# Attention scores on one-head 32-row tiles, with the maxima subtracted by an extra TensorE product

### What is the reference?

```python
q = (xn @ wq).reshape(B, S, H, hd)
k = (xn @ wk).reshape(B, S, H, hd)
v = (xn @ wv).reshape(B, S, H, hd)
att = jnp.einsum('bqhd,bkhd->bhqk', q, k) / np.float32(np.sqrt(hd))
p = jax.nn.softmax(att, axis=-1)
o = jnp.einsum('bhqk,bkhd->bqhd', p, v).reshape(B, S, D) @ wo + x
```

### Which lines change?

Each head gets a tile of 32 contraction rows of its own (4 elements x 6 terms, the rest zero), so the masked copies of the queries and the ones in the keys go. The score products read 32 rows in place of 128. The maxima stay in a tile `mT` (two of them), two tiles' worth at a time, not four. A further product `b_less`, with weights of -1 and 0 (`take`), accumulates their negative onto the scores one step after `b_half` has filled the bank. The transposed maxima go through the second pass's ring of banks. The second pass runs four slots behind, not eight, and the preparation of a unit has eight steps, not nine.

```diff
-TROWS = AE * QUADS
-QROWS = TERMS * TROWS
+TROWS = ROWS // AE
-MT = TILES // 2
+MT = 2
+RING = 3
-LEAD = 8
+LEAD = 4
-PREP_SLOTS = 9
-OWN_AT = 2
-MAX_AT = [MT * (g + 1) + 1 for g in range(MAXIMA)]
+PREP_SLOTS = 8
+MAX_AT, MAX_STEP = [MT * (g + 1) + 1 for g in range(MAXIMA)], 1
...
+def ring():
+
+    place = {}
+    for i in range(SLOTS + LEAD):
+        for f in range(QUADS):
+            if i >= LEAD:
+                place["exp", i - LEAD, f] = len(place)
+            if i in MAX_AT and f == MAX_STEP:
+                place["max", MAX_AT.index(i)] = len(place)
+    return place
...
-                            sp.dma_start(dst[t * TROWS:(t + 1) * TROWS], part_a[:, i, q]).then_inc(a_stacked[i], 16)
-
-            def spread_max(g):
-
-                u, s, t = where(g * MT)
-                sp.wait_ge(mT_done, g + 1)
-                sp.sem_inc(sp_seen, 1)
-                for j in range(QUADS):
-                    r = QROWS + PARTS * j
-                    sp.dma_start(q_rows[u][r:r + PARTS, j, t:t + MT, s * L:(s + 1) * L],
-                                 mT[j * PARTS * MT:(j + 1) * PARTS * MT]).then_inc(m_in, 16)
+                            sp.dma_start(dst[t::TROWS], part_a[:, i, q]).then_inc(a_stacked[i], 16)
...
-                m = nc.tensor.matmul(A_BANK[(a * QUADS + j) % 3][:, i * L:(i + 1) * L], q_rows[u][:, j, t, q0:q0 + P],
-                                     k_rows[u][:, t, s * L:(s + 1) * L], start=True, stop=True)
+                m = nc.tensor.matmul(A_BANK[(a * QUADS + j) % 3][:, i * L:(i + 1) * L],
+                                     q_rows[u][rows_of(j), t, q0:q0 + P], k_rows[u][rows_of(j), t, s * L:(s + 1) * L],
+                                     start=True, stop=True)
...
             def b_ready(T, f):
-                n = T * QUADS + f
-                if f == 0 and T % MT == 0:
-                    pe.wait_ge(m_in, (T // MT + 1) * (16 * QUADS))
-                if n >= 3:
-                    pe.wait_ge(b_exp, n - 2)
+                e = place["exp", T, f]
+                if e >= RING:
+                    pe.wait_ge(b_taken, e - RING + 1)
 
             def b_half(T, f, i):
 
                 u, s, t = where(T)
-                n, j = T * QUADS + f, b_head(f)
+                j = b_head(f)
                 k0 = s * L + i * P
-                m = nc.tensor.matmul(B_BANK[n % 3][:, i * L:(i + 1) * L], k_rows[u][:, t, k0:k0 + P],
-                                     q_rows[u][:, j, t, s * L:(s + 1) * L], start=True, stop=True)
+                nc.tensor.matmul(B_BANK[place["exp", T, f] % RING][:, i * L:(i + 1) * L],
+                                 k_rows[u][rows_of(j), t, k0:k0 + P], q_rows[u][rows_of(j), t, s * L:(s + 1) * L],
+                                 start=(i == 0), stop=False, skip_group_check=True)
+
+            def b_less(T, f, i):
+
+                j = b_head(f)
+                if f == 0 and i == 0 and T % MT == 0:
+                    if T == 0:
+                        pe.wait_ge(take_set, 1)
+                    pe.wait_ge(b_taken, place["max", T // MT] + 1)
+                m = nc.tensor.matmul(B_BANK[place["exp", T, f] % RING][:, i * L:(i + 1) * L],
+                                     take[rows_of(j), T % MT], mT[T // MT % 2][rows_of(j)],
+                                     start=False, stop=True, skip_group_check=True)
                 if i == 1:
                     m.then_inc(b_mm, 1)
...
                 for f in range(QUADS):
 
-                    halves = []
-                    if 0 <= T < SLOTS:
-                        b_ready(T, f)
-                        halves.append((b_half, T))
+                    ahead = T * QUADS + f + 1
+                    if 0 <= ahead < SLOTS * QUADS:
+                        b_ready(ahead // QUADS, ahead % QUADS)
                     if i < SLOTS:
                         a_ready(i, f)
-                        halves.append((a_half, i))
                     for half in range(2):
-                        for fill, tile in halves:
-                            fill(tile, f, half)
+                        if 0 <= ahead < SLOTS * QUADS:
+                            b_half(ahead // QUADS, ahead % QUADS, half)
+                        if i < SLOTS:
+                            a_half(i, f, half)
+                        if 0 <= T < SLOTS:
+                            b_less(T, f, half)
+                    if i in MAX_AT and f == MAX_STEP:
+                        turn_max(MAX_AT.index(i))
...
-                if k == 8:
-                    dve.wait_ge(a_stacked[0], (u + 1) * (16 * TERMS))
-                    for j in range(QUADS):
-                        own_rows(u, 0, j)
-
-            def own_rows(u, s, j):
-
-                of_seq = slice(s * L, (s + 1) * L)
-                nc.vector.tensor_scalar(q_rows[u][:, j, :, of_seq], q_dense[:, :, of_seq], w["quad"][:, j:j + 1], None,
-                                        ALU.mult).then_inc(q_by_dve, 1)
```

More of the change, by code:

```diff
@@ L126 @@
 FOURTH = [("a_wqk", (2, P)), ("a_wv", (D,)), ("a_wo", (D,)), ("a_ln", (2,)), ("a_w1", (FFN,)),
-          ("a_w2", (NF, D)), ("a_b1", (NF,)), ("a_b2", (D,)), ("quad", (QUADS,))]
+          ("a_w2", (NF, D)), ("a_b1", (NF,)), ("a_b2", (D,)), ("take", (MT,))]
 def size(shape):
@@ L210, in build @@
         called, v_mean = sb("called", [P, 1]), sb("v_mean", [P, LAYERS * RH])
-        minus_one, zero = sb("minus_one", [P, 2, QUADS, MT]), sb("zero", [P, 2, QUADS, MT])
         x1 = two("x1", [P, NC, D])
@@ L224, in build @@
         mx = [sb(f"mx{h}", [P, 2, TILES, QUADS]) for h in range(OURS)]
-        m_neg, m_left = sb("m_neg", [P, 2, QUADS, MT]), sb("m_left", [P, 2, QUADS, MT])
+        m_left = sb("m_left", [P, 2, QUADS, MT])
         m_part = sb("m_part", [P, 2, P], BF16)
-        mT = sb("mT", [P, L], BF16)
+        mT = two("mT", [P, L], BF16)
+        take = sb("take", [P, MT, P], BF16)
         def attention_operands(u):
-            return (sb(f"q_rows{u}", [P, QUADS, TILES, UNIT], BF16), sb(f"k_rows{u}", [P, TILES, UNIT], BF16),
+            return (sb(f"q_rows{u}", [P, TILES, UNIT], BF16), sb(f"k_rows{u}", [P, TILES, UNIT], BF16),
                     sb(f"v_ones{u}", [P, NC, AH, VW]))
         operands = [attention_operands(0)]
-        q_dense = sb("q_dense", [P, TILES, UNIT], BF16)
         with ExitStack() as rs:
@@ L307, in build @@
         a_stacked = sems("aq_stacked ak_stacked")
[L308 to L312, removed]
+        av_mm, av_ready = sems("av_mm av_ready")
+        a_mm, a_max, b_mm, b_taken, apv_mm, pv_out, sums_moved, pv_moved, pv_rest = sems(
+            "a_mm a_max b_mm b_taken apv_mm pv_out sums_moved pv_moved pv_rest")
+        m_part0, m_left_done, m_part1, m_part2, m_turn, take_set = sems(
+            "m_part0 m_left_done m_part1 m_part2 m_turn take_set")
         sums_inv, att_done, ao_mm, o_done, o_turn, oT_done = sems("sums_inv att_done ao_mm o_done o_turn oT_done")
@@ L326, in build @@
         A_BANK, PV_BANK = bank[0:3], bank[3]
-        B_BANK, SHARED = bank[4:7], bank[7]
+        B_BANK, SHARED = bank[4:4 + RING], bank[7]
+        place = ring()
         EXPERT_BANK = [(bank[0], bank[1]), (bank[2], bank[4]), (bank[5], bank[6]), (bank[1], bank[2])]
@@ L374, in stack_terms @@
             def stack_terms(u, i):
-                part_of, dst, seen = (Q_PART, K_PART)[i], (q_dense, k_rows[u])[i], []
+                part_of, dst = (Q_PART, K_PART)[i], (q_rows[u], k_rows[u])[i]
                 sp.wait_ge(ones_set, u + 1)
                 sp.sem_inc(sp_seen, 1)
-                if i == 0 and u > 0:
-                    sp.wait_ge(q_by_dve, SPU * QUADS)
-                    sp.sem_inc(sp_seen, 1)
                 for q in range(PARTS):
@@ L430, in _ @@
                     i, = at
-                    for g in range(MAXIMA):
-                        if i == MAX_AT[g]:
-                            spread_max(g)
                     for h in tails(i, COLLECT_AT):
@@ L485, in project @@
                 t.then_inc(done, 1)
-            PREP_OUT = ((2, hT_done), (3, a_part_left[0]), (5, a_part_left[1]), (7, av_ready))
             def retention(u, l, s):
@@ L569, in prepare @@
                 b = PREP[u]
-                if u > 0 and k in (2, 3, 5, 7):
-                    after_maxima(PREP_AT + k)
                 if k == 2:
@@ L585, in prepare @@
                     project(b, hT_a, w["a_wv"], av_mm)
-            def after_maxima(i):
-                if m := sum(at < i for at in MAX_AT):
-                    pe.wait_ge(mT_done, m)
             def turn_max(g):
[L593 to L601, removed]
+                e = place["max", g]
                 pe.wait_ge(m_part2, g + 1)
+                if e >= RING:
+                    pe.wait_ge(b_taken, e - RING + 1)
                 for q in range(2):
-                    t = nc.tensor.matmul(chunk(SHARED, q), m_part[:, q], ident_bf[:], start=True, stop=True)
+                    t = nc.tensor.matmul(chunk(B_BANK[e % RING], q), m_part[:, q], ident_bf[:], start=True, stop=True)
```

(65 more changed lines are left out.)

### What does the profiler show before the change?

How to read it: one execution, slowest core, us unless ns; L and a number is a source line. 1 busy time by engine, 2 the same in 40 slices (tenths; PEclk the granted TensorE clock), 3 DMA queues, 4 the chain that set the end, 5 groups by cost and what they waited for, 6 DMA issues and landing times.

```text
span 338.3 us, 5180 instructions; the slowest of 8 cores (334.2 to 338.3 us)
## 1 busy us (share of the span) xinstructions
PE 261.4 (77%) x1976; PEld 158.3 (47%) x1976; DVE 209.4 (62%) x427; ACT 136.1 (40%) x254; POOL 72.3 (21%) x106
## 2 busy tenths in 40 slices
PE   0869994896999957964095877299999999888692
PEld 0426873565457844652022343145455545334582
DVE  2576846543568456473599888968888888020234
ACT  1031033241121332443000165167867777977520
POOL 4730002121000012224403069512011010200122
PEclk9978997698799976998555699589999999999988
DMA  7900000000000000005800290000010010010201
GB/s 161 327 10 0 3 2 0 0 2 0 1 0 2 3 0 0 2 0 88 98 0 3 49 132 11 2 2 3 17 24 2 11 26 5 8 28 2 31 17 47
DMA packets 6576, 9.46 MB, mean 28 GB/s; under 512 B 840, under 2 KB 5768, under 8 KB 6424
## 3 DMA queue, kind: packets, MB, share of 16 engines
q1 hardware_dynamic: 6456, 9.07, 13.3%
q0 software_dynamic: 96, 0.07, 0.2%
HBM read 4.21 MB, written 0.52 MB: 14 GB/s over the span
## 4 chain that ended last, share of the span: by engine, by line
PE 56%; DVE 23%; ACT 6%; issue 5%; DMA 4%; POOL 3%; SPq 1%; POOLq 0%; DVEq 0%; ACTq 0%
PE bank L660 10%; PE bank L645 8%; PE bank L628 6%; PE bank L499 6%; DVE mx L1103 5%; PE bank L462 5%; PE bank L450 4%; PE bank L484 3%; DVE q_rows L1098 3%; PE bank L563 3%; DVE xh L175 2%; PE bank L676 2%; ACT pv_s L829 2%; DMA k_rows<-part_a 2%; DVE xh_a L175 2%
## 5 line engine op out<-in xcount | busy, mean ns | idle before, releaser
L1103 DVE TENSOR_REDUCE mx<-bank 128x2 f32<-128x512 f32 x128 | 82.1, 687 | 17.8 <-PE bank L628 17.3
L820 ACT ACTIVATE prob_a<-bank 128x512 f32<-128x512 f32 x128 | 71.2, 604 | 32.3 <-PE bank L645 32.1
L628 PE MATMUL bank<-k_rows,q_rows 128*128 128x256 bf16 x256 | 63.9, 307 | 13.0 <-DMA k_rows<-part_a 8.2
L645 PE MATMUL bank<-q_rows,k_rows 128*128 128x256 bf16 x256 | 57.5, 279 | 8.7 <-DVE mx L1103 8.7
L660 PE MATMUL bank<-prob_a,v_ones 128*8 128x256 f32 x512 | 39.8, 384 | 4.9 <-ACT pv_s L829 3.1
L645 PEld LDWEIGHTS bank<-q_rows,k_rows 128*128 128x128 bf16 x256 | 23.9, 99 | 39.3 <-issue 19.8
L628 PEld LDWEIGHTS bank<-k_rows,q_rows 128*128 128x128 bf16 x256 | 24.6, 104 | 27.4 <-DVE mx L1103 14.9
L1038 DVE TENSOR_TENSOR scratch<-bank,pack 128x512 f32<-128x512 f32 x32 | 20.2, 685 | 14.1 <-PE bank L450 13.9
L167 POOL TENSOR_TENSOR var<-mv,eps 128x4 f32<-128x4 f32 x10 | 2.0, 199 | 121.3 <-DVE mv L160 121.3
L1111 DVE RECIPROCAL att_d<-att_d 128x256 f32<-128x256 f32 x4 | 7.0, 1748 | 27.0 <-DMA att_d<-pv_s 27.0
L1098 DVE TENSOR_SCALAR q_rows<-q_dense,pack 128x2048 bf16<-128x2048 bf16 x12 | 17.5, 1498 | 4.3 <-DMA q_dense<-part_a 4.3
(11 more groups left out here) (130 smaller groups left out, 383.5 us busy)
## 6 DMA issues: line engine op xcount, KB each, us to landing
q_dense<-part_a SPq DMA_DIRECT2D x12, 128.0 KB, 3.6
k_rows<-part_a SPq DMA_DIRECT2D x12, 128.0 KB, 5.3
pack<-third SPq DMA_DIRECT2D x1, 1286.0 KB, 13.6
pack<-second SPq DMA_DIRECT2D x1, 901.0 KB, 10.3
pack<-fourth SPq DMA_DIRECT2D x1, 837.0 KB, 15.1
pack<-first SPq DMA_DIRECT2D x1, 580.0 KB, 6.2
x<-x SPq DMA_DIRECT2D x2, 256.0 KB, 5.4
q_rows<-mT SPq DMA_DIRECT2D x32, 6.0 KB
```

What stands on the lines that cost most here:

```text
L628: m = nc.tensor.matmul(A_BANK[(a * QUADS + j) % 3][:, i * L:(i + 1) * L], q_rows[u][:, j, t, q0:q0 + P], k_rows[u][:, t, s * L:(s + 1) * L ...
L645: m = nc.tensor.matmul(B_BANK[n % 3][:, i * L:(i + 1) * L], k_rows[u][:, t, k0:k0 + P], q_rows[u][:, j, t, s * L:(s + 1) * L], start=True, ...
L820: nc.scalar.activation(prob_a[T % 2][:, b_head(f)].rearrange("p k q -> p (k q)"), B_BANK[n % 3][:], ACT.Exp, scale=AE ** -0.5).then_inc(b_ ...
L1103: nc.vector.tensor_reduce(mx[a // TILES][:, :, a % TILES, j], A_BANK[(a * QUADS + j) % 3][:].rearrange("p (q k) -> p q k", q=2), AX.X, ALU.max
```

### How long did it take before?

| | |
|---|---|
| time | 343.84 us (two runs, 343.62 to 344.07) |
| the profiled execution | 340.26 us |
| its span on the slowest core | 338.3 us |
| PE busy | 261.4 us (77%) |
| VectorE (DVE) busy | 209.4 us (62%) |
| ScalarE (ACT) busy | 136.1 us (40%) |
| GpSimd (POOL) busy | 72.3 us (21%) |
| mean granted PE clock on that core | 0.874 |
| maxima, L1103 | 128 pieces, mean 687 ns |
| exponentials, L820 | 128 pieces, mean 604 ns |

### Faster or slower?

Slower: a run takes 3.8% more time than it did.

The changed kernel takes 355.82 us (median of 11 runs), the kernel before 342.70 us beside it (10 runs). The ratio is 1.0381, with a 95% interval of 1.0324 to 1.0438: 3.8% slower, where 320 us was forecast. The profiled execution took 352.22 us, and its slowest core spans 350.1 us. On the chips of the runs further down, most executions, those of the kernel before too (352.06 and 351.43 us there), have one die or both with a lower mean clock and a longer span than the other cores, and in the kept traces such cores stand at 0.81, or go back and forth between 0.81 and 0.50, in the early part of the attention stage.

What follows compares the result with a forecast made beforehand. The prediction took TensorE (PE) to limit the attention stage. Masks 10 + 2 us and dropped slots 12 us, less 1 us for the clock, gave 23 us: 344 - 23 = 321 us; it predicted 320 us, range 308 to 332.

Steps and rivals of the forecast that it cites:

- the term for the clock: PE in early attention slots, which now also carry the second pass, at clock 0.50: 1 us given back.
- the slower side: Attention stage: non-overlapping 32-row tiles make 28 full slots 23 us longer; 352 us with clock partly 0.50; slower chance 0.07.
- A start each 0.05 to 0.1 us: Score and maxima products on 32-row tiles in PE overlap, so six cost about what four did.
- The rival built on tiles that don't overlap: 32-row bf16 tiles run serially on PE, 24 products at 0.11 us, a slot 4.0 us; slower chance 0.07.
- The loop of waits: Attention slot: PE waits for the exponential of two steps back; 0.65 + 2 x 1.02 + 0.53 = 3.2 us, no gain.
- The masking: Query masking by head removed from VectorE: 10 us from the chain, 2 us from pieces for other sequences.
- the shorter lead: Attention stage: second pass four slots behind instead of eight, so four slots go, 4 x 3.1 = 12.4 us.
- 142.2 - 23 = 119: Whole attention stage: 142.2 us before, less the forecast's summed saving of 23 us.

### Why was the prediction wrong?

**The main cause: PE's clock.** The step that failed is the term for the clock. The forecast let it be 0.50 in early slots only and gave back 1 us for that. What happened: from about 240 us the changed kernel ran at 0.50 on all eight cores, on seven of them until near 325 us, and a slot (one tile of four heads) took 5.01 us; at 1.00 it took 3.48 us, on the same core before the fall and on another one while its clock was back. The last 18 slots, from the first output projection on, took 324.1 - 232.5 = 91.6 us, 5.09 each; at 3.48 they would take 62.6. By this estimate the clock costs 29 us there, and without it the kernel would have taken about 327 us, less than before. In the kernel before, the same projection (L484) and the last value products (L660) stand in the chain of waits at

```profile
252.60 0.68 PE bank L484 x4
...
310.15 1.05 PE bank L660 x16
```

so the same 18 slots took 311.2 - 252.6 = 58.6 us, with the clock at 1.00.

The forecast did name 352 us for the slower side, with the clock at 0.50 for part of the stage. But there the clock stood beside tiles that don't overlap, and these do. That 352 lies near the measured 355.8 us is luck.

**Why it fell.** The forecast judged PE by time: products that overlap are a gain. They are, but a score product then works 32 of the 128 rows, and the work of a step shrinks to 0.24 us, with idle time behind it. With four unused products of 128 rows x 256 columns added in each slot, the clock stood at 1.00 in all 40 stretches of 10 us between 240 and 290 us (five on each of eight cores), and the kernel took 348.0 us; with the same four on 32 rows it was at 1.00 in 13, and the kernel took 367.2 us; unchanged, in 1. PE's waits were alike in the first two, 5.6 and 5.4 us in those 50 us on the cores compared. So the rows at work decide there. They are not the whole cause: with four PSUM banks for the second pass in place of three (and two for the first), the 32-row products kept the clock at 1.00 in 32 of 40 stretches and at 0.50 in none. What the longer ring changes for the clock is not isolated. PE's idle time at 1.00 was as short when the scores and the product for the maxima stood in the same step on the ring of three (6.6 us of 50, against 6.8 with the fourth bank), and there 25 of 40 stretches show 0.50. Open, too, is why all eight cores of the changed kernel fell between 235 and 240 us, and why one of them recovered.

**The overlap.** "A start each 0.05 to 0.1 us" was a little too dear: six products take 0.24 us, 0.04 each. The rival built on tiles that don't overlap was wrong in that.

**The loop of waits, mis-sized.** The forecast summed 3.2 us for a slot, with PE waiting for the exponential of two steps back. The loop is there: with the fourth bank PE's wait for exponentials nearly vanished, a slot took 3.14 us and the kernel 332.7 us against 352.1 us before on the same chip (ratio 0.9405). Its size was 3.48 us. The term left out is by all signs the copy of value products that ScalarE does between two exponentials each second slot: it takes 0.59 us and stands in the chain of waits each second slot, and for two slots the sum is 2 x 0.28 = 0.56 us short; one gap of PE behind it was 1.46 us. Over 18 slots that is 5 us. The loop cost more than that, as the loss of the clock went with it: with the fourth bank both are gone.

**The masking and the shorter lead.** The forecast took 12 us for the masks and 12.4 us for four slots that go when the second pass runs four slots behind and not eight. In the changed kernel slots 0 to 17 took 69.1 us to the first output projection. Before, the same projection stood at slot 22, 252.6 - 169.0 = 83.6 us after the start; less four slots of 3.19 us that is 70.9. So the removed masks, 10 us of stall in the chain, brought under 2 us net: slots 4 to 17 now carry both passes, up to 210 us at a mean clock of 0.50 to 0.83. With the fourth bank, on a core that stood at 1.00 from 185 us on, slots 0 to 17 took 62.4 us and the whole stage 121.2 us, where 142.2 - 23 = 119 had been forecast. So these terms can be had where the clock stays up.

**The start.** Unforecast, the first scores came at 163.4 us, not 169.0. The last store of the keys stands in the chain of waits ahead of them with 6.76 us before (first line) and 2.40 us after (second):

```profile
162.13 6.76 DMA k_rows<-part_a
```

```profile
160.87 2.40 DMA k_rows<-part_a
```

That softened the result.

### What carries over to other kernels?

Packing small products side by side on PE shortens its work and leaves rows of the array unused: before counting the gain, ask what PE does in the time set free, and price the stage at both clocks (here 3.48 and 5.01 us a slot). A fill one step ahead takes one bank out of the ring; count what a ring still allows with every other piece that its consumer does in between. When cores of one execution differ in span, compare their granted clocks first: here that gave the price of a slot at either level without a run.

### What did the runs show of the hardware?

- PE's clock doesn't follow the busy share of the profile. It stood at 1.00 with PE busy 6.71 of 10 us in the changed kernel, and at 0.50 with 9.57 of 10 in the one with four added products of 32 rows (where the lower clock itself lengthens the products). The Trainium skill (TensorE: Matmul & The Clock Gate, Part 1) tells of a gate with two states that is set by how busy PE has been recently; 0.50 and 1.00 in the rows here agree with its levels, and "busy" has to be read with the rows at work: the same four products kept the clock at 1.00 in 40 of 40 stretches on 128 rows, and in 13 of 40 on 32.
- The cores of one program can part. With the scores and the product for the maxima in the same step, one core of a single execution ended at 319.1 us with a mean clock of 0.889 and another at 383.4 us with 0.667. The changed kernel itself ranged from 351.8 to 375.7 us in five runs on one chip.
- In later runs cores stood at 0.81, between the two levels, over tens of us in the early attention stage. Means of 0.71 over 10 us there are no level of their own: on the two cores read in stretches of 1 us, one with two added products of 128 rows and one with four of 32 rows, they come apart into 0.81 and 0.50. What sets 0.81 wasn't tried.
- Stores of the same 128 KB into every eighth partition landed in 2.4 to 2.5 us, those into 16 neighbouring ones in 3.6 to 5.3 (medians of 12). It was not isolated.
